# Half-group hand-overs in the first feed-forward: normed rows turned, and the residual added, in two parts

**Profiler page.** One profiled execution on the slowest core, in us unless ns is written; L12 is line 12 of the kernel. 1 busy time (PEld: TensorE's weight loads), 2 busy tenths in 40 slices (PEclk: granted clock), 3 DMA queues, 4 the chain that ended last, 5 costly groups with the idle time before them and its releaser, 6 DMA issues.

```text
span 1223.2 us, 30795 instructions
## 1 busy us (share of the span) xinstructions
PE 1063.7 (87%) x9234; PEld 768.0 (63%) x9234; DVE 868.5 (71%) x2318; ACT 529.1 (43%) x953; POOL 512.8 (42%) x879
## 2 busy tenths in 40 slices
PE   6789999999999698989898669999999999756665
PEld 5567788777778466665664336676666666534444
DVE  4555656656666357576758669999999999578887
ACT  4313233222223211111113436666666666668886
POOL 1235444444444122222212034555555555566664
PEclk8779999999999899999999979999999999979998
DMA  8623222333223100000003686777777776640000
GB/s 227 160 62 94 83 84 86 94 94 94 86 81 91 31 1 1 0 0 0 0 1 69 138 173 152 161 169 163 163 161 166 163 163 142 201 133 26 26 26 31
DMA packets 121107, 116.08 MB, mean 95 GB/s; under 512 B 44868, under 2 KB 114023, under 8 KB 121063
## 3 DMA queue, kind: packets, MB, share of 16 engines
q1 hardware_dynamic: 119430, 115.20, 37.9%
q10 hardware_dynamic: 1632, 0.34, 0.1%
HBM read 79.15 MB, written 36.00 MB: 94 GB/s over the span
## 4 chain that ended last, share of the span: by engine, by line
PE 58%; DVE 20%; issue 8%; ACT 5%; SPq 4%; POOL 2%; DMA 1%; DVEq 1%; POOLq 0%; ACTq 0%
PE bank L1561 27%; PE bank L1719 6%; DVE nm L1326 5%; PE bank L1847 5%; PE bank L1833 4%; PE bank L1802 4%; PE bank L1655 3%; DVE hT L1258 2%; PE bank L1644 2%; PE bank L1925 2%; DVE yn L1247 2%; ACT v_all L1054 1%; POOL rs L731 1%; DVE v_all L1446 1%; ACT v_all L1049 1%
## 5 line engine op out<-in xcount | busy, mean ns | idle before, releaser
L1326 DVE TENSOR_REDUCE nm<-bank 112x1 f32<-112x375 f32 x512 | 252.8, 539 | 33.9 <-PE bank L1802 33.1
L985 ACT ACTIVATE pT<-bank 125x448 f32<-125x448 f32 x384 | 184.9, 543 | 87.8 <-PE bank L1833 86.3
L1802 PE MATMUL bank<-ks,qs 96*128 96x375 bf16 x512 | 163.5, 332 | 8.9 <-DVE nm L1326 7.6
L1833 PE MATMUL bank<-qs,ks 128*128 128x112 bf16 x1536 | 137.9, 214 | 5.7 <-DMA qs<-mrow 5.4
L1833 PEld LDWEIGHTS bank<-qs,ks 128*128 128x128 bf16 x1536 | 111.9, 99 | 29.5 <-issue 5.4
L1847 PE MATMUL bank<-pT,vaug 125*32 125x112 f32 x3072 | 101.1, 264 | 0.6 <-ACT pT L985 0.5
L936 ACT ACTIVATE yT<-bank,bcol,gcol 128x448 f32<-128x448 f32 x48 | 32.2, 721 | 160.3 <-PE bank L1701 160.3
L1719 PE MATMUL bank<-wffT,hT 128*112 128x256 f32 x384 | 99.0, 391 | 0.0
L1561 PE MATMUL bank<-wv1T,ctxT 128*125 128x256 f32 x384 | 88.0, 379 | 0.0
L1561 PE MATMUL bank<-ctxT,wk1T 128*128 128x375 f32 x256 | 86.3, 479 | 0.0
L917 ACT ACTIVATE pr<-bank,ebias 112x375 f32<-112x375 f32 x32 | 18.3, 573 | 156.2 <-DVE ebias L1178 156.2
(11 more groups left out here) (206 smaller groups left out, 2298.1 us busy)
## 6 DMA issues: line engine op xcount, KB each, us to landing
k_parts_dram<-kp SPq DMA_DIRECT2D x192, 93.8 KB, 3.5
ks<-k_parts_dram SPq DMA_DIRECT2D x64, 281.2 KB, 4.1
cnat<-in_ctx_dram SPq DMA_DIRECT2D x32, 375.0 KB
ks<-k_parts_dram SPq DMA_DIRECT2D x64, 187.5 KB, 4.2
ks<-k_parts_dram SPq DMA_DIRECT2D x64, 93.8 KB, 3.8
q_parts_dram<-qp SPq DMA_DIRECT2D x48, 112.0 KB, 2.2
qs<-q_parts_dram SPq DMA_DIRECT2D x64, 84.0 KB, 3.4
x_stream<-in_x_dram SPq DMA_DIRECT2D x4, 896.0 KB, 13.6
```

What stands on the lines that cost most here:

```text
L985: act.activation(pT[:, u % 6, :], B3[u % 3][0:TP], ACT.Exp).then_inc(probs_made, 1)
L1326: dve.tensor_reduce(nm[:, h:h + 1], scores[0:L], AX_X, ALU.max, negate=True).then_inc(head_max_taken, 1)
L1802: mm(A3[h % 2 if first else h % 3], qs[par][0:KS, h * L:h * L + P], ks[par][0:KS, h * T:(h + 1) * T], start=True, stop=True).then_inc(max_ ...
L1833: last = mm(B3[c][:, j * L:(j + 1) * L], ks[par][:, h * T + c * TP:h * T + c * TP + P], qs[par][:, h * L:(h + 1) * L], start=True, stop=True)
```

**Timings so far.**

| what | before |
|---|---|
| median of 3 runs | 1227.3 us |
| profiled execution, its own time | 1225.0 us |
| its span | 1223.2 us |
| mean granted clock | 0.961 of full speed |
| PE busy in the span | 1063.7 us (87%) |
| DVE busy in the span | 868.5 us (71%) |
| PE busy in 470 to 540 us, one pass of the stage | 63.16 of 70.00 us |
| DVE busy there | 47.77 of 70.00 us |
| granted clock there | 0.98 |

**Computes.**

```python
h = x                                   # x is layer-normed
for blk in range(3):
    i0, i1 = (2 * blk, 2 * blk + 1)
    y = _qlora_linear(h, qweights[i0], scales[i0], biases[i0], lora_a[i0], lora_b[i0])
    y = _layernorm(y, ln_gamma[blk], ln_beta[blk])
    y = jax.nn.gelu(y, approximate=False)
    y = _qlora_linear(y, qweights[i1], scales[i1], biases[i1], lora_a[i1], lora_b[i1])
    h = y + h
return h
```

**Change tried.** Each of the three hand-overs now has two signals, one for batches 0 and 1 of the group and one for 2 and 3. The turn makes four transposes per signal, ordered by batch. The residual is four instructions of 224 columns where it was two of 448, and the first linear waits for each half. The turning back at the end of a group waits for both halves. The counts that are waited for are doubled.

```diff
-            def norm_group(s, first):
+            def norm_group(s, first, half_made=None):
 
                 for t in range(GB):
+                    if t == GB // 2 and half_made is not None:
+                        last.then_inc(half_made, 1)
...
-                norm_group(s, (2 * i + s) * GB).then_inc(rows_normed[s], 1)
+                norm_group(s, (2 * i + s) * GB, rows_normed[s]).then_inc(rows_normed[s], 1)
...
                     for t in range(2 * half, 2 * half + 2):
                         last = dve.tensor_scalar(yn[s][:, t, :], LIN[s][:, t, :], mv2[s][:, t, 0:1], rs2[s][:, t:t + 1],
                                                  ALU.subtract, ALU.mult)
-                last.then_inc(rows_normed[s], 1)
+                    last.then_inc(rows_normed[s], 1)
...
                 dve.wait_ge(lin2_made[s], 3 * i + k + 1)
-                for c in range(KC):
-                    last = dve.scalar_tensor_tensor(hT[s][:, c, :], YT[s][:, c, :], b2col[:, k, c:c + 1],
-                                                    hT[s][:, c, :], ALU.add, ALU.add)
-                last.then_inc(residual_added[s], 1)
+                for half in range(2):
+                    two = slice(2 * half * L, (2 * half + 2) * L)
+                    for c in range(KC):
+                        last = dve.scalar_tensor_tensor(hT[s][:, c, two], YT[s][:, c, two], b2col[:, k, c:c + 1],
+                                                        hT[s][:, c, two], ALU.add, ALU.add)
+                    last.then_inc(residual_added[s], 1)
...
-            def turned(s):
-                for c in range(KC):
-                    for t in range(GB):
-                        last = pe.transpose(YT[s][:, c, t * L:(t + 1) * L], yn[s][:, t, c * P:(c + 1) * P], ident[0:L, 0:L])
-                return last
-
             def turn(i, k, s):
-                pe.wait_ge(rows_normed[s], 4 * i + k + 1)
-                turned(s).then_inc(rows_turned[s], 1)
+                for half in range(2):
+                    pe.wait_ge(rows_normed[s], 2 * (4 * i + k) + half + 1)
+                    for t in range(2 * half, 2 * half + 2):
+                        for c in range(KC):
+                            last = pe.transpose(YT[s][:, c, t * L:(t + 1) * L], yn[s][:, t, c * P:(c + 1) * P], ident[0:L, 0:L])
+                last.then_inc(rows_turned[s], 1)
...
-                else:
-                    pe.wait_ge(residual_added[s], 3 * i + k)
-                for t in range(GB):
-                    mm(LIN[s][:, t, :], ones3[:, :], b1parts[:, k, :], start=True, stop=False)
-                    for c in range(KC):
-                        last = mm(LIN[s][:, t, :], hT[s][:, c, t * L:(t + 1) * L], wffT[:, 2 * k, c, :],
-                                  start=False, stop=(c == KC - 1))
-                    last.then_inc(lin1_made[s], 1)
+                for half in range(2):
+                    if k > 0:
+                        pe.wait_ge(residual_added[s], 2 * (3 * i + k) - 1 + half)
+                    for t in range(2 * half, 2 * half + 2):
+                        mm(LIN[s][:, t, :], ones3[:, :], b1parts[:, k, :], start=True, stop=False)
+                        for c in range(KC):
+                            last = mm(LIN[s][:, t, :], hT[s][:, c, t * L:(t + 1) * L], wffT[:, 2 * k, c, :],
+                                      start=False, stop=(c == KC - 1))
+                        last.then_inc(lin1_made[s], 1)
...
             def turn_back(i, s):
-                pe.wait_ge(residual_added[s], 3 * i + NBLK)
+                pe.wait_ge(residual_added[s], 2 * (3 * i + NBLK))
```

**Forecast.** The prediction took the stage as bound by TensorE with one closed chain through VectorE. It summed 8 + 2.6 - 0.8 = 9.8 us, less 1.6 for added waits, about 8: 1227.3 to 1219 us, range 1214 to 1225.

**Effect.** About level: a run takes 0.44% less time than it did.

| | before | after |
|---|---|---|
| median (10 runs each, same sessions) | 1224.63 us | 1219.81 us (1215.99 to 1223.21) |
| ratio to the kernel before, 95% interval | 1 | 0.9956 [0.9944, 0.9968] |
| span of the profiled execution | 1223.2 us | 1217.9 us |
| mean granted clock of that execution | 0.961 | 0.956 |
| first to last gelu of the stage | 220.20 us (426.87 to 647.07) | 214.45 us (426.85 to 641.30) |

The kernel is 0.44% faster, 5.4 us by the ratio (0.32% to 0.56% by its interval). The forecast was 8 us off 1227.3; with more runs the kernel before stands at 1224.63, and so the time forecast, 1219, was met while the gain is two thirds of the one forecast.

The account below looks back on a forecast made before the run.

Parts of the forecast that it names:

- the middle step: First linear starts at about 504.6 instead of 505.12: 0.5 us, four such steps in each of four passes, 8 us.
- the added waits: No weights can be loaded ahead before each added wait: say 0.1 us a step, 1.6 us lost.
- the cost of narrower instructions: Residual on VectorE: four narrower instructions take about 1.5 us against 1.27; the extra 0.25 us falls into idle time.
- 0.9 us won at each of three entries: Where groups enter, half of 1.75 us of low-clock transposes moves into the 2.89 us wait: 2.6 us together.
- the turning back at the end of a pass: End of each pass: it needs the whole residual, which comes 0.2 us later; 4 x 0.2 = 0.8 us lost.
- The way to slower: Added waits empty TensorE's pipeline, 0.6 us a step against 0.5 gained; longer residual delays statistics; near 1234 us; slower 0.05.
- The most likely case: Whole kernel: faster by over 0.5%, chance 0.67.
- the next one: Whole kernel: time within 0.5% of the kernel before, chance 0.28.

**Why the prediction was right about the step and too high about the gain.**

The main cause of the measured 0.9956: in each of the 16 middle steps of the first feed-forward TensorE starts the first linear 0.47 us sooner, 7.5 us in all, and nearly all of it comes from the residual in two parts (0.40 us a step when it alone was changed). About 4 us are given back where new groups enter, chiefly because the granted clock is low there for longer than in the kernel before, 0.5 us behind the last pass, and 2 us come from the very first entry, which has become quicker. A step is the time from one group's gelu to the next group's; a middle step is one with no group entering, an entry the arrival of two new groups between two passes.

**Right: the middle step.** The prediction read from the rows that the turn would fill the 0.43 us wait for the normed rows and that the first half of the residual would release the first linear 0.5 us sooner, times 16 makes 8 us. Measured: 8.71 and 8.79 us became 8.24 and 8.31, 7.5 us over the 16 steps. The prediction then took off 1.6 us for the added waits; only 0.5 of the 8 are missing. Taking each part away shows which one pays. With only the turn in two parts the steps stayed at 8.71 and 8.79 us, because the wait for the residual grew from 0.20 to 0.58 us. With only the residual in two parts they took 8.30 and 8.38. So the wait of 0.43 us, the larger one in the trace of the kernel before, was worth nothing by itself, and the one of 0.20 us was worth 0.40.

**Right: the cost of narrower instructions, and that it is off the path in the middle steps.** Forecast were 1.5 us for four residual instructions of 224 columns against 1.27 for two of 448; they took 1.51 to 1.53, some 0.12 us for each added one, and VectorE had idle time for it there. The Trainium skill, "VectorE: DVE Perf Modes", section "The TRN2 errata", says that instructions on SBUF data pay a fixed extra time each. The trace agrees in so far as the same columns in twice the instructions take 0.25 us more; as one input of these is in SBUF and the other in PSUM, it does not show which of the two costs it.

**Wrong: 0.9 us won at each of three entries, 2.6 in all.** That term took half of the transposes at 1.75 us, from the only entry of the three that ran at the low clock. At full clock the eight take 0.98 us, and the turn in two parts shortens an entry by 0.36 us: 22.42 us against 22.78, at the one entry at full clock of the kernel with nothing but the turn in two parts. And the turning back at the end of a pass, put down as 0.2 us lost, waits 0.83 us for the residual instead of 0.20: the turn ahead of it ends sooner, the residual does not. That costs 0.5 us a pass (14.98 against 14.48 us from the last gelu of a pass to the first of the next), 2.0 and not 0.8 in four passes. With the turning back awaited by halves as well, 0.4 us a pass came back (14.54 us); that kernel measured 0.9938 [0.9917, 0.9959]. Even with the clock full, the entries take 0.1 to 0.2 us more than before (22.96 against 22.78), not 0.9 less.

**Missed altogether: the granted clock behind the entries.** The prediction counted every wait at one clock. In the changed kernel TensorE waits 2.24 + 0.30 us at an entry and the first linear behind it takes 5.4 to 5.6 us instead of 3.9, at three entries of three, in two traces alike; in the kernel before it waits 2.89 us and two of three such linears are at full clock. With four useless matmuls put into the wait of the changed kernel the clock stayed full, the stage took 4.9 us less, and the ratio was 0.9916 (1215.30 us) instead of 0.9956. That is what these stretches cost it; by its trace they cost the kernel before 1.6 us, at one entry (24.41 against 22.8 us). Against this stands the first entry of the stage, where all five traces of kernels with the turn in two parts show 7.9 us and the three of kernels with the whole turn 10.0. TensorE waits 1.34 us ahead of it where it waited 2.74, and the granted clock was 0.83 in the stretch before and 1.00 after.

```profile
426.90:436.90 10.00, 9.50 (x36) 6.04 (x34) 5.16 (x14) 1.35 (x3) 1.87 (x4) 0.83 0.00 0
```

```profile
426.90:434.80 7.90, 7.81 (x36) 5.10 (x34) 4.77 (x15) 1.32 (x3) 1.86 (x4) 1.00 0.00 0
```

So the ledger is 7.5 + 2.1 - 3.8 = 5.8 us in the stage by the traces, less 0.5 us behind its last gelu, 5.3 us in the span. Of the 3.8 us of loss 3.3 are clock (4.9 less 1.6) and 0.5 what the turning back costs beyond what the turn wins.

**The way to slower,** an emptied pipeline at each added wait, did not happen. In the middle step the eight transposes take 1.18 us where they took 0.98, 0.2 us, all of it inside the wait that they fill; the first linear has no such gap.

**Luck.** The gain of the first entry, 2.1 us, stood in no term of the prediction and made up for more than half of what the later entries lost. The most likely case, faster by over 0.5%, had 0.67, and the measured 0.44% lies in the next one. The range of 1214 to 1225 held the time, helped by the kernel before being 2.7 us quicker in ten runs than in the first three; at 1224.63 us the kernel before lies in that range itself.

**Open:** what decides whether the clock falls behind a wait. The length of the wait alone does not: it fell behind 2.24 + 0.30 us and stayed full behind 2.89 us in the kernel before. That the steps ahead of the entry are denser in the changed kernel (the waits of 0.43 and 0.20 us are gone) does not explain it either: with only the turn in two parts the steps are as long as before, the wait at an entry is 1.99 us, and the clock fell at two entries of three; with the turning back by halves the waits are those of the changed kernel and it fell at two of three. With only the residual in two parts, waits of 3.1 to 3.2 us, it fell at every entry. The runs show that filling the wait ends it, but no rule. The Trainium skill, "TensorE: Matmul & The Clock Gate", Part 1, says that the clock is gated by recent activity of the engine. The filling agrees with that. The same part of the Trainium skill also says that the number of slow matmuls at the start of a kernel changes between executions. Here, in the middle of the kernel, two traces of the changed kernel do not differ so: 9.36 and 9.43, 9.61 and 9.62, 9.68 and 9.69 us.

**What to carry to other kernels.**

Where two waits stand beside each other on the path, here the normed rows and the residual, price them together, and by what the work behind them needs last: the turn in two parts alone moved the step by 0 us, the residual alone by 0.40, both by 0.47. Before counting what a shorter wait is worth, look at the granted clock of the work behind it in every pass and not in one, and take only full-clock durations into the sum. A hand-over by halves pays in full only if its consumers all take it by halves; the one that was left whole (the turning back) gave 0.4 us a pass away.

**What the runs showed of the hardware that was not expected.**

- A wait of TensorE of 2.0 to 3.2 us was followed by a stretch at the low clock or by none, and the shorter wait was not the safer one: 1.99 us was followed by it at two of three entries, 2.89 us at one of three. In the changed kernel the lengths of these steps repeated within 0.1 us in a second execution (9.36, 9.61, 9.68 us and 9.43, 9.62, 9.69).
- Useless matmuls in such a wait made the kernel faster: 214.45 to 209.57 us in the stage, 0.9956 to 0.9916 by the ratios.
- Removing waits elsewhere can go with a loss of clock: with the residual alone in two parts, 6.5 us were gained in the middle steps and 5.0 us lost at the three later entries, 3.6 of them in the steps behind, and the ratio was 0.9997.
- The idle time that the profile puts before a matmul can understate what the wait holds up: 0.20 us in brackets, 0.36 us from start to start.
